# Leaf biases of a three-tree stage: one four-byte product against two products of two-byte parts

## What was changed

The biases are loaded twice, into rows 0 to 15 and 16 to 31 of each tree's 32 rows. In the experts' stage, VectorE splits them: rows 0 to 15 get the leading two-byte part, rows 16 to 31 the rest's, and a second slice gets what is then left of the upper rows. The path matrix repeats the leaves in columns 16 to 31, so that one two-byte comparison, `sel`, serves both the row writes and the bias products. Each bias product of four bytes over 16 rows becomes two products of two bytes over 32 rows. The cast of the path matrix moves from the start of the tree stage to the experts' stage.

```diff
+        b2s = sb("b2s", [96, 2, D], BF16)
+        b2h = sb("b2h", [96, D], BF16)
+        b2d = sb("b2d", [96, D])
-        rights = sb("rights", [96, 1])
+        rights = sb("rights", [96, 2])
-        selT = at(18432, (T * P,), 96)
-
-        selb = [at(17408 + 256 * n, (CW,), 96, BF16) for n in range(2)]
+        sel = at(18432, (T * P,), 96, BF16)
...
-                sp.dma_start(b2[32 * n:32 * n + LV, :], A[name + "_b2"]).then_inc(ld["tree"], 16)
+                for u in range(2):
+                    o = 32 * n + LV * u
+                    sp.dma_start(b2[o:o + LV, :], A[name + "_b2"]).then_inc(ld["tree"], 16)
...
             def rows_out(c):
-                sp.wait_ge(S_("tr_sel"), 2 * (c + 1))
-                sp.dma_start(leaf_rows[:, CW * c:CW * c + CW], selb[c % 2]).then_inc(leaf_out[c % 2], 16)
+                sp.wait_ge(S_("tr_sel"), c + 1)
+                sp.dma_start(leaf_rows[:, CW * c:CW * c + CW], sel[:, CW * c:CW * c + CW]).then_inc(leaf_out[c % 2], 16)
...
             def leaves_out(g2):
-                r = slice(32 * w, 32 * w + LV)
+                r = slice(32 * w, 32 * w + 32)
...
-                    pe.matmul(o, b2[r, :], selT[r, CW * c:CW * c + CW], start=True, stop=False)
+                    for u in range(2):
+                        pe.matmul(o, b2s[r, u, :], sel[r, CW * c:CW * c + CW], start=(u == 0), stop=False)
...
-                        pe.matmul(o, selT[r, tt:tt + P], b2[r, :], start=True, stop=False)
+                        for u in range(2):
+                            pe.matmul(o, sel[r, tt:tt + P], b2s[r, u, :], start=(u == 0), stop=False)
...
             chain(dve.tensor_copy(gx[:], ps(7)[:, 128:128 + 4 * B].rearrange("p (k b) -> p k b", b=B)))
+            dve.wait_ge(ld["tree"], 16 * 23)
+            dve.tensor_copy(pathb[:], path[:]).then_inc(S_("tr_path"), 1)
+
+            chain(dve.tensor_copy(b2h[:], b2[:]))
+            chain(dve.scalar_tensor_tensor(out=b2[:], in0=b2h[:], scalar=rights[:, 1:2], in1=b2[:], op0=ALU.mult,
+                                           op1=ALU.add))
+            chain(dve.tensor_copy(b2s[:, 0], b2[:]))
+            chain(dve.tensor_tensor(b2d[:], b2s[:, 0], b2[:], ALU.subtract))
+            dve.tensor_scalar(b2s[:, 1], b2d[:], rights[:, 1:2], None, ALU.mult).then_inc(S_("tr_path"), 1)
...
-            dve.wait_ge(ld["tree"], 16 * 20)
-            dve.tensor_copy(pathb[:], path[:]).then_inc(S_("tr_path"), 1)
             layernorm(5)
...
                     dve.wait_ge(S_("tr_z"), c)
-                    if c >= 3:
-
-                        dve.wait_ge(leaf_out[(c - 1) % 2], 16)
-                    dve.tensor_scalar(selT[:, cc], ps(3 + c)[0:96, :], rights[:, 0:1], None, ALU.is_equal).then_inc(S_("tr_sel"), 1)
-                    dve.tensor_scalar(selb[(c - 1) % 2], ps(3 + c)[0:96, :], rights[:, 0:1], None,
-                                      ALU.is_equal).then_inc(S_("tr_sel"), 1)
+                    dve.tensor_scalar(sel[:, cc], ps(3 + c)[0:96, :], rights[:, 0:1], None, ALU.is_equal).then_inc(S_("tr_sel"), 1)
```

More of the change, by code:

```diff
@@ L1050, in _ @@
             pe.wait_ge(S_("ln_ev"), 6 * CH + 2)
-            pe.wait_ge(ld["tree"], 16 * 20)
-            pe.wait_ge(S_("tr_path"), 1)
+            pe.wait_ge(ld["tree"], 16 * 23)
+            pe.wait_ge(S_("tr_path"), 2)
             for c in range(CH):
@@ L1073, in leaves_out @@
                 c, w = divmod(g2, 3)
-                r = slice(32 * w, 32 * w + LV)
+                r = slice(32 * w, 32 * w + 32)
                 pe.wait_ge(S_("lf_m"), 2 * (g2 + 1))
                 if g2 == 0:
-                    pe.wait_ge(S_("tr_sel"), 2 * CH)
+                    pe.wait_ge(S_("tr_sel"), CH)
                 if g2 >= 2:
@@ L1917, in tree_paths @@
     path = np.zeros((32 * trees, 32 * trees), np.float32)
-    rights = np.full((32 * trees, 1), -1, np.float32)
+    rights = np.full((32 * trees, 2), -1, np.float32)
     for tree in range(trees):
@@ L1923, in tree_paths @@
                 right = leaf >> (depth - 1 - level) & 1
-                path[32 * tree + node, 32 * tree + leaf] = 2 * right - 1
+                path[32 * tree + node, 32 * tree + leaf:32 * tree + 32:2 ** depth] = 2 * right - 1
                 node = 2 * node + 1 + right
                 count += right
-            rights[32 * tree + leaf] = count
+            rights[32 * tree + leaf:32 * tree + 32:2 ** depth, 0] = count
+            rights[32 * tree + leaf, 1] = 0
     return path, rights
```

## The computation

```python
cur = zeros(N)
for _ in range(4):                       # 15 nodes, 16 leaves
    score = einsum('nd,nd->n', xf, node_w[cur]) + node_b[cur]
    cur = 2 * cur + 1 + (score >= 0)
sel = one_hot(cur - 15, 16)
hidden = relu(einsum('nd,ldh->lnh', xf, w1) + b1) * sel.T[:, :, None]   # 16 leaves x 64
out = einsum('lnh,lho->no', hidden, w2) + sel @ b2
```

## Where the time went without the edit

| what | value |
| --- | --- |
| time, median of three runs | 823.74 us (817.42 to 823.92) |
| profiled execution, own time | 817.24 us |
| profiled execution, span | 815.5 us |
| TensorE matmul busy | 743.4 us (91%) |
| VectorE busy | 528.5 us (65%) |
| ScalarE busy | 422.6 us (52%) |
| GpSimd busy | 314.8 us (39%) |
| mean granted TensorE clock | 0.969 of full speed |

### Its profile

The page is one execution under the profiler, slowest core; times in us unless marked ns, Lnnn a source line. Parts: engine busy times, 40 slices in busy tenths (PEclk is TensorE's granted clock), DMA queues, the critical chain, the costliest instruction groups (busy, mean ns, idle before and its releaser), DMA issues.

```text
span 815.5 us, 17398 instructions
## 1 busy us (share of the span) xinstructions
PE 743.4 (91%) x6651; PEld 462.6 (57%) x6651; DVE 528.5 (65%) x1008; ACT 422.6 (52%) x1454; POOL 314.8 (39%) x240
## 2 busy tenths in 40 slices
PE   8799999999887778998996899996989999999997
PEld 5688788878663223334473566664543464544646
DVE  5867866868747999997567877775564424324334
ACT  2636456565554867781203899992424234234221
POOL 1366513131323979894722588874010000000000
PEclk9999999999997999999996899998999999999999
DMA  7311530230000000000000000000004742243201
GB/s 194 89 29 46 128 103 26 80 103 13 2 2 26 1 0 1 1 0 27 1 1 0 2 2 2 3 3 12 1 0 123 114 90 54 65 78 65 52 0 52
DMA packets 24364, 32.47 MB, mean 40 GB/s; under 512 B 3466, under 2 KB 18554, under 8 KB 24122
## 3 DMA queue, kind: packets, MB, share of 16 engines
q1 hardware_dynamic: 24282, 31.36, 16.5%
HBM read 29.91 MB, written 1.44 MB: 38 GB/s over the span
## 4 chain that ended last, share of the span: by engine, by line
PE 35%; DVE 10%; POOL 8%; ACT 4%; issue 4%; DMA 1%; PEldq 0%; DVEq 0%; SPq 0%; ACTq 0%; POOLq 0%; PEld 0%
PE bank L1068 9%; PE bank L1084 7%; POOL pool L480 5%; PE bank L1091 4%; DVE pool L1446 3%; POOL pool L472 3%; PE bank L973 2%; ACT bank L1803 2%; DMA pool<-leaf_rows 1%; DVE xn L1173 1%; PE bank L1029 1%; PE bank L955 1%; PE bank L1082 1%; ACT pool L1769 1%; PE bank L584 1%
## 5 line engine op out<-in xcount | busy, mean ns | idle before, releaser
L1910 ACT ACTIVATE pool<-bank,b 128x512 f32<-128x512 f32 x96 | 66.0, 687 | 114.4 <-PE bank L1068 114.4
L462 POOL TENSOR_TENSOR pool<-pool,rs 128x1024 f32<-128x1024 f32 x32 | 60.7, 1896 | 139.2 <-DVE rs L1266 139.2
L1769 ACT ACTIVATE pool<-bank,nmx 128x128 f32<-128x128 f32 x256 | 89.8, 411 | 9.9 <-DVE nmx L1361 8.8
L1712 ACT ACTIVATE pool<-bank,nmx 128x128 f32<-128x128 f32 x256 | 89.8, 422 | 0.1
L513 POOL TENSOR_TENSOR pool<-pool 128x512 f32<-128x512 f32 x64 | 81.4, 1300 | 16.9 <-ACT pool L1813 16.8
L1068 PE MATMUL bank<-xnT,w 128*128 128x512 f32 x192 | 84.9, 592 | 0.0
L480 POOL TENSOR_TENSOR pool<-pool,rs 128x1024 f32<-128x1024 f32 x32 | 60.6, 1896 | 52.1 <-DVE rs L1387 51.6
L1446 DVE TENSOR_TENSOR_SCAN pool<-bank,pool 128x512 f32<-128x512 f32 x64 | 76.2, 1208 | 2.7 <-issue 2.1
L564 POOL MEMSET pool<- 128x2048 f32 x1 | 1.8, 1804 | 189.1 <-PE bank L1084 189.1
L1712 ACT ACTIVATION_READ_ACCUMULATOR pool<-bank,nmx 128x1 f32 x256 | 67.4, 263 | 0.0
L918 PE MATMUL bank<-pool,ident 128*128 128x512 f32 x128 | 66.1, 602 | 0.0
(11 more groups left out here) (202 smaller groups left out, 1462.6 us busy)
## 6 DMA issues: line engine op xcount, KB each, us to landing
pool<-in_ctxT SPq DMA_DIRECT2D x32, 192.0 KB, 4.4
pool<-leaf_rows SPq DMA_DIRECT2D x12, 512.0 KB, 9.7
bselb<-leaf_rows SPq DMA_DIRECT2D x12, 512.0 KB, 10.3
cx<-in_ctx SPq DMA_DIRECT2D x8, 192.0 KB, 2.5
ctxT<-in_ctxT SPq DMA_DIRECT2D x1, 1536.0 KB, 9.6
x_sb<-in_x SPq DMA_DIRECT2D x4, 256.0 KB, 9.6
w<-in_q_w SPq DMA_DIRECT2D x2, 512.0 KB, 4.1
w<-in_k_w SPq DMA_DIRECT2D x2, 512.0 KB, 4.3
```

Of the source, the lines that this page charges most:

```text
L462: g.tensor_tensor(own, own, rs[:, t % 2, 8 * half:8 * half + 8, None].broadcast_to([P, 8, KEYS]), ALU.mult).then_inc(S_("xa_norm"), 1)
L1712: ex = act.activation(prob[t % 2][:, h, :], ps(g)[:, P * j:P * j + P], ACT.Exp, bias=nmx[:, h:h + 1], accum_out=sm[:, t % 2, h:h + 1])
L1769: ex = act.activation(prob1[t % 2][:, h, :], ps(g)[:, P * m:P * m + P], ACT.Exp, bias=nmx1[:, h:h + 1], accum_out=sm1[:, t % 2, h:h + 1])
L1910: act.activation(hT[g2 % 2][:, k, :], ps(n % 4), ACT.Relu, bias=b1[:, w, k:k + 1]).then_inc(S_("lf_h"), 1)
```

## Measured

Run time went down by 1.3%.

The changed kernel takes 810.7 us, median of six executions (808.42 to 816.22), against 823.3 us for the kernel before in six of its own (817.42 to 824.6). The ratio is 0.9865, with an interval of 0.983 to 0.9899: faster by 8 to 14 us where 5.7 were forecast.

What follows compares the result with a forecast made beforehand. The prediction took TensorE to set the end in the tree stage. Gains of 3.4 + 1.6 + 0.7, about 5.7 us, led from 823.7 to 818.0 us, range 810.5 to 820.5.

Steps and rivals of the forecast that it cites:

- TensorE sets the end there: Tree stage: waits run through TensorE's hidden, bias and output products almost without a gap, so bias product savings come off the end.
- What a pair gains: Tree stage bias products: 0.42 us for each of eight groups, 3.4 us; 0.1 for each of sixteen tiles, 1.6 us.
- The selection: Ahead of the tree stage's groups: removing the second comparison takes 0.67 us off the wait for the DMA.
- The split of the biases is free: Experts' stage: six small VectorE operations, about 0.2 to 0.3 us each, fit in a 2.6 us wait and cost nothing.
- A slower end: Whole kernel: slower by over 1%, given a chance of 0.03.
- within 1%: Whole kernel: time changes by no more than 1%, given a chance of 0.67.

## Afterwards

### Why the forecast had the side right and the size too small

**The main cause.** The bias products are on TensorE's path in each of the twelve groups, and they became shorter: the pair of instructions that each comes to (two of a four-byte product before, two two-byte products after) fell from 1.05 to 0.53 us in eight groups and from 0.41 to 0.21 us in sixteen tiles, 7.4 us together. With the products alone changed, and the schedule ahead of them put back, the kernel took 815.5 us against 825.5 for the kernel before. With the products of before and the new selection it took 822.2 against the same 825.5, an interval that reaches to no change. The traces show it without the scatter: from the end of the first group's output products to the end of the span it is 177.5 us before and with the new selection alone, 170.7 with the products alone and in the changed kernel.

**TensorE sets the end there: right.** The prediction had the chain of waits run through TensorE's products almost without a gap, so that what a bias product gives up comes off the end. Without any bias product the kernel took 800.5 us against 825.5 for the kernel before; the kernel before lost 24.9 us that way and 12.6 us by the change, 12.3 us apart. The price of the pairs in the changed kernel, with what they cost the output products behind them, is 8 x (0.53 + 0.19) + 16 x (0.21 + 0.20) = 12.3 us: it came off whole.

**What a pair gains: mis-sized, and this is the step that failed.** The prediction took what the pair costs beyond its two products (0.17 and 0.16 us) for a fixed price of a change of shape, kept it for the two-byte pair, and so had 0.63 and 0.31 us, gains of 3.4 and 1.6 us. Measured were 0.53 and 0.21 us, gains of 4.2 and 3.2. Less than half of the miss lies in the two products themselves, put at 0.46 and, as an estimate, 0.15 us, where 0.43 and 0.11 were measured over 96 rows; the rest is the remainder. That remainder is no fixed price: it is the load of the pair's first weights, 183 ns in four bytes and 92 ns in two, which isn't hidden behind the product ahead; it was left at 0.17 and 0.16 us and measured 0.10 for both. With the same two-byte products over 96 rows instead of 32 the load is issued 0.43 us ahead of its product and the pair takes 0.43 us. The Trainium skill, TensorEngine Tiling (Array Packing), Key Properties, says that a change of the tiling mode drains TensorE; if a product over 32 rows stands in another mode than one over 128, the traces agree, with the load starting only when the products ahead have ended at 32 rows and 0.43 us ahead of its own product at 96. On loading ahead, the Trainium skill, TensorE: Matmul & The Clock Gate, Step-by-step: what each phase is for, has loads pulled ahead of running products where the row groups don't conflict or where the load goes to the background weight buffer. The loads over 128 and 96 rows are pulled ahead here, while a product over 128 rows runs; which of the two conditions lets them is not shown.

**The selection: right.** The prediction gave 0.7 us for the second comparison of each chunk, which is gone. From the first hidden product to the second row write it is 5.38 us before and 4.68 after in two traces of like clock there, 0.70 less; the cast of the path matrix, 0.20 us on the path before, is gone as well.

**The split of the biases is free: right.** The prediction had the cast and the five operations of the split fit into a wait of VectorE in the experts' stage. The six took 0.20 to 0.46 us each, the largest more than the 0.2 to 0.3 estimated, but VectorE still waits for TensorE behind them, 0.42 us instead of 2.56.

**A slower end** had a chance of 0.03. It would have needed a high price for each step from four-byte into two-byte products, and no run shows one: from a four-byte product into the 32-row pair it is 0.10 us, and into the 96-row pair nothing that shows.

**The sum.** 7.4 + 0.7 + 0.2 = 8.3 us stand in the pieces of the chain, 2.6 more than forecast. Between the medians lie 12.6 us. Most of the rest goes with the granted clock: over the executions of each kernel the time rises by about 0.65 us for each 0.001 that the mean clock falls (fitted within kernels over the executions with a recorded clock; 0.5 to 0.8), and the changed kernel's twelve ran at a mean of 0.965 (811.9 us), the twenty-five of the kernel before whose clocks were recorded at 0.961 (823.7 us). By that fit the clock accounts for some 3 us of 11.8 and leaves about 9, near the 8.3. Whether the change raises the clock stays open: the lower level appears in the node products (a granted clock of 0.68 in the second trace of either) and in the first group of both kernels (0.81 and 0.83), and in stages ahead of the tree stage that the two have alike; no run isolated it. The prediction made "within 1%" its likeliest case; the ratio of 0.9865 is beyond that, by the mis-sized pair and by the clock together. The 810.7 us lie 0.2 us inside the range of 810.5 to 820.5 us; its lower end had been set for the scatter of the times, 6.5 us, and not for a larger gain of the pairs, so that the range held is in part luck.

### What to carry to other kernels

Where products over few rows stand between products over all rows, count the bared weight loads at both ends beside the products: here 0.10 and 0.19 us of a price of 0.72. Filling the other rows with zeros, so that a product runs over 96 rows, removed both and took the changed kernel from 812.3 to 806.3 us, one execution of each at a like mean clock. Before a difference of 1% is read from two traces, compare the pieces of the chain at the same granted clock, not the spans: the two first spans differ by 1.0 us where the kernels differ by some 8 to 9.

### What was not expected of the hardware

The output products behind a pair over 16 or 32 rows, 7.06 us for sixteen instructions, were taken as undisturbed; without a pair ahead, or with one over 96 rows, they take 6.87 us, 0.19 less, the load of their first weights (190 ns). A two-byte product of 512 columns between four-byte ones costs its 0.22 us and no more when the rows are 96.
